# Numerators and denominators of linear attention from one product of 132 columns

**Trace summary.** One profiled execution on the slowest core, in us unless ns is written; L12 is line 12 of the kernel. 1 busy time (PEld: TensorE's weight loads), 2 busy tenths in 40 slices (PEclk: granted clock), 3 DMA queues, 4 the chain that ended last, 5 costly groups with the idle time before them and its releaser, 6 DMA issues.

```text
span 3136.6 us, 32673 instructions
## 1 busy us (share of the span) xinstructions
PE 2618.2 (83%) x12590; PEld 2219.4 (71%) x12590; DVE 1100.0 (35%) x2538; ACT 426.8 (14%) x751; POOL 1469.3 (47%) x1003
## 2 busy tenths in 40 slices
PE   0058867998997999999994888589999978898698
PEld 0058766877876888888883877478888867776476
DVE  3097973223223220001115000243446345433432
ACT  0000101111111000000000333210002221111222
POOL 2377777777778777777773666572000000000000
PEclk9996767999998999999996999899999989888899
DMA  9966663445443576666663899744434322222000
GB/s 363 352 194 204 203 190 30 74 58 86 67 57 54 105 191 150 150 147 157 152 132 102 302 299 299 188 75 111 111 108 141 101 79 89 82 82 62 31 17 25
DMA packets 238697, 424.93 MB, mean 135 GB/s; under 512 B 136897, under 2 KB 156234, under 8 KB 222666
## 3 DMA queue, kind: packets, MB, share of 16 engines
q1 hardware_dynamic: 108874, 364.30, 37.4%
q0 software_dynamic: 129696, 58.87, 14.6%
HBM read 366.03 MB, written 97.03 MB: 148 GB/s over the span
## 4 chain that ended last, share of the span: by engine, by line
PE 70%; DVE 16%; DMA 5%; another core or an unknown queue 3%; ACT 2%; issue 2%; SPq 1%; POOL 0%; DVEq 0%; POOLq 0%; ACTq 0%
PE PS L909 24%; PE PS L878 9%; PE PS L1002 7%; PE PS L730 7%; PE PS L718 6%; DMA big<-in_L_experts 4%; PE PS L738 3%; PE PS L1078 3%; PE PS L711 2%; PE PS L962 2%; DVE hid L1245 2%; PE PS L840 2%; PE PS L970 2%; PE PS L805 2%
## 5 line engine op out<-in xcount | busy, mean ns | idle before, releaser
L909 PE MATMUL PS<-big,hid 125*125 125x256 f32 x3750 | 831.2, 383 | 0.5 <-ACT big L659 0.5
L489 POOL DMA_INDIRECT weight_cells<-wts,addr x416 | 666.2, 1602 | 302.8 <-issue 148.0
L909 PEld LDWEIGHTS PS<-big,hid 125*125 125x125 f32 x3750 | 708.7, 190 | 111.7 <-ACT big L659 1.3
L489 POOL DMA_INDIRECT count_cells<-cnt,addr x416 | 658.7, 1583 | 208.9 <-issue 141.6
L840 PE MATMUL PS<-hid,big 128*128 128x32 f32 x832 | 145.4, 347 | 186.8 <-DMA cols<-in_L_cols 102.2
L878 PE MATMUL PS<-big,hid 125*125 125x256 f32 x1250 | 286.4, 390 | 0.3 <-DVE big L1332 0.3
L840 PEld LDWEIGHTS PS<-hid,big 128*128 128x128 f32 x832 | 145.1, 273 | 190.0 <-DMA cols<-in_L_cols 102.4
L878 PEld LDWEIGHTS PS<-big,hid 125*125 125x125 f32 x1250 | 241.2, 195 | 38.0 <-DVE big L1332 0.7
L962 PE MATMUL PS<-hid,big 128*128 128x128 f32 x1024 | 129.9, 281 | 32.8 <-DMA big<-in_L_experts 32.8
L962 PEld LDWEIGHTS PS<-hid,big 128*128 128x128 f32 x1024 | 121.8, 195 | 40.0 <-issue 39.8
L1002 PE MATMUL PS<-big,hid 125*125 125x257 f32 x630 | 144.9, 383 | 0.7 <-DMA hid<-count_cells 0.3
(11 more groups left out here) (276 smaller groups left out, 3029.2 us busy)
## 6 DMA issues: line engine op xcount, KB each, us to landing
big<-in_L_experts SPq DMA_DIRECT2D x64, 1026.0 KB, 7.6
hid<-weight_cells SPq DMA_DIRECT2D x100, 500.0 KB, 3.6
weight_cells<-big POOLq DMA_DIRECT2D x25, 1562.5 KB, 38.6
count_cells<-zero_strip SPq DMA_DIRECT2D x25, 1562.5 KB, 8.4
hid<-weight_cells SPq DMA_DIRECT2D x125, 312.5 KB, 2.9
hid<-weight_cells SPq DMA_DIRECT2D x50, 562.5 KB, 3.9
big<-keys SPq DMA_DIRECT2D x26, 1024.0 KB, 4.7
hid<-count_cells SPq DMA_DIRECT2D x50, 500.0 KB, 3.5
```

The source lines that it names most:

```text
L489: g.indirect_dma_start(to, bass.IndirectOffsetOnAxis(ap=addr[:, j:j + 1], axis=0), value[:, j:j + 1], None, compute_op=ALU.add).then_inc(S ...
L909: ins = T.matmul(bank(HB0 + q % HBN)[0:TP, 0:D], ring(k % RING, CHW)[0:TP, (d - lo) * TP:(d - lo + 1) * TP], HOP_IN[h][:, d, 0:D], start=( ...
```

**Timings so far.**

| what | value |
|---|---|
| median of 3 runs | 3144.57 us (3134.63 to 3144.91) |
| the profiled execution | 3138.38 us, span 3136.6 us |
| mean granted TensorE clock | 0.921 |
| TensorE products (PE) | 2618.2 us busy, 83% of the span |
| TensorE weight loads (PEld) | 2219.4 us, 71% |
| VectorE (DVE) | 1100.0 us, 35% |
| ScalarE (ACT) | 426.8 us, 14% |
| GpSimd (POOL) | 1469.3 us, 47% |
| chain that ended last, by engine | PE 70%, DVE 16%, DMA 5% |

**Computes.**

```python
q_phi = _phi(q)                                   # (nodes, 8 heads, 32)
k_phi = _phi(k)
kv = jnp.einsum('blhd,blhe->bhde', k_phi, v)      # one 32x32 matrix for each head
k_sum = k_phi.sum(axis=1)
z = 1.0 / (jnp.einsum('blhd,bhd->blh', q_phi, k_sum) + 1e-06)
out = jnp.einsum('blhd,bhde,blh->blhe', q_phi, kv, z)
```

**Patch.**

`dens` is gone and `kvbd`'s 132 columns are now one product. Each product's 132 output columns lie side by side: tiles 0 to 2 of half k in bank 1 + 2k, tiles 3 and 4 in bank 2 + 2k. VectorE adds the small constant to the denominators in two instructions (one for each group of tiles) and multiplies in four (two for each half).

```diff
         upper = ps[0:TP, BT * D:2 * BT * D].rearrange("p (s f) -> p s f", s=BT)
-        dens = ps[0:TP, 0:BT * 8].rearrange("p (s k c) -> p s k c", s=BT, k=2)
+        NUM = P + 4
+        GROUPS = ((0, 3), (3, 2))
+
+        def num_of(k, s0, n):
+
+            b = 1 + 2 * k + s0 // 3
+            return bank(b)[0:TP, s0 % 3 * NUM:(s0 % 3 + n) * NUM].rearrange("p (s c) -> p s c", s=n)
+
+        def den_of(s0, n):
+            both = ps[0:TP, 512:512 + 2048].rearrange("p (k g x) -> p k g x", k=2, g=2)[:, :, s0 // 3, 0:n * NUM]
+            return both.rearrange("p k (s c) -> p k s c", s=n)[:, :, :, P:NUM]
...
                 for s in range(BT):
                     for k in range(2):
-                        T.matmul(upper[:, s, k * P:(k + 1) * P], pT[:, k, s, :], kvbd[:, k, 0:P], start=True, stop=True)
-                        ins = T.matmul(dens[:, s, k, :], pT[:, k, s, :], kvbd[:, k, P:P + 4], start=True, stop=True)
+                        ins = T.matmul(num_of(k, s, 1)[:, 0, :], pT[:, k, s, :], kvbd[:, k, 0:NUM], start=True, stop=True)
                 ins.then_inc(S("m2_num"), 1)
...
                 dve.wait_ge(S("m2_num"), q + 1)
-                link(V.tensor_scalar(zt[:, :, :, :], dens, 1e-6, None, ALU.add))
+                for s0, n in GROUPS:
+                    ins = V.tensor_scalar(zt[:, s0:s0 + n, :, :].rearrange("p s k c -> p k s c"), den_of(s0, n), 1e-6, None, ALU.add)
+                link(ins)
                 link(V.reciprocal(zt[:, :, :, :], zt[:, :, :, :]))
                 for k in range(2):
-                    ins = V.tensor_tensor(r5[:, :, k * P:(k + 1) * P].rearrange("p s (h c) -> p s h c", h=4),
-                                          upper[:, :, k * P:(k + 1) * P].rearrange("p s (h c) -> p s h c", h=4),
-                                          zt[:, :, k, :].unsqueeze(3).broadcast_to([TP, BT, 4, 32]), ALU.mult)
+                    for s0, n in GROUPS:
+                        ins = V.tensor_tensor(r5[:, s0:s0 + n, k * P:(k + 1) * P].rearrange("p s (h c) -> p s h c", h=4),
+                                              num_of(k, s0, n)[:, :, 0:P].rearrange("p s (h c) -> p s h c", h=4),
+                                              zt[:, s0:s0 + n, k, :].unsqueeze(3).broadcast_to([TP, n, 4, 32]), ALU.mult)
```

**Forecast.** TensorE was taken to bound the kernel where the change acts. Ten stages at 2.15 us give 21.5 us, plus perhaps 2 us in the first group, less 4.5 us for VectorE: 19 us, to 3125.5 us, range 3113 to 3138 us.

**Effect.** The kernel now needs 1.1% less time.

The changed kernel takes 3102.95 us (median of 6 runs, 3102.14 to 3107.37) beside 3137.55 us for the kernel before (median of 6, 3134.63 to 3144.91). The ratio is 0.9893, interval 0.9879 to 0.9907: 1.07% faster, 34.6 us by the medians. The profiled execution took 3107.37 us, its span is 3105.6 us, the mean granted clock 0.924.

The account below looks back on a forecast made before the run.

Parts of the forecast that it names:

- That TensorE bounds the kernel there, and that a thin product costs about as much as one of 128 columns: Numerator stage, both layers: TensorE 83% busy, weight load sets a 4-column product's length; dropping ten of twenty saves 2.15 us.
- That the slow clock outlasts the stage as long as before, so that the gain in layer 1 is 2.15 us a stage again: Layer 1, stage after a pause: other work replaces removed work at clock 0.50, gain 2.15 us; taken as likelier.
- The case that the prediction priced at 3115 us: Layer 1: the full 4.2 us of each 8.5 us low-clock stage is gained, giving 3115 us.
- That layer 0's groups at the high clock gain 2.15 us each: Layer 0, numerator stage at the higher clock: 4.39 us falls to an estimated 2.25 us, 2.15 us less.
- That the first group of layer 0, all at the low clock, gains 2 us more: Layer 0, first group, slow clock throughout: perhaps 2 us gained beyond the 2.15 us a stage.
- That VectorE's three more instructions cost 0.45 us a group: VectorE's denominators and multiplications: three more instructions at 0.15 us each, 0.45 us, which TensorE waits for before its next transposes.
- The other side, that VectorE's longer chain sets every step and brings more idle time and low clock: Both layers: VectorE's chain, 0.45 us longer, sets following steps, TensorE idles more; about 3150 us; chance of slower 4%.

**Why the time fell by 34.6 us and not by 19.**

The main cause: in each of ten stages the kernel made ten products of only 4 columns, and these cost twice, once by their own length and once by the low clock of TensorE that went with them. The run that shows the second: with every thin product replaced by one of 132 columns, so with just as many products, as many weight loads and more columns, the kernel took 3120.85 us where with the thin products in the same layout it took 3143.88 us. In layer 1's last group TensorE then worked for 6.1 us at the low level from the start of the stage on, and not for 13.5. The change takes both costs away.

**The starting point.** The forecast of 3125.5 us was a gain of 19 us on 3144.57 us, the median of three runs of the kernel before. Six runs gave 3137.55 us. Of the 22.6 us between forecast and measurement 7.0 come from this, and 15.6 from the gain itself.

**That TensorE bounds the kernel there, and that a thin product costs about as much as one of 128 columns: right.** At the high clock a stage of twenty products lasted 4.39 us and one of ten lasts 2.35 us. The saving is 2.04 us, where 2.15 us was forecast. An instruction took 4.39 / 40 = 0.11 us on average, and with every thin product replaced by one of 132 columns the stage took hardly more, 4.60 us. The Trainium skill ("TensorE: Matmul & The Clock Gate", section "LDWEIGHTS (loading the stationary operand)") says that a weight load lasts by the columns of the weights, divided by 1.2 for nanoseconds. That is an estimate of 104 ns for 125 columns, and at the high clock the trace agrees. At the low clock an instruction of the stage took 8.49 / 40 = 0.21 us, twice as long.

**That the slow clock outlasts the stage as long as before, so that the gain in layer 1 is 2.15 us a stage again: wrong. This is the step that failed.** The forecast took it that work which leaves the slow stretch is replaced there by other work. In the last group the stage went from 8.49 to 3.89 us, and the 74 instructions behind it from 18.59 to 16.17 us, all at the high clock. The slow stretch was not moved onto other work but ended earlier: 7.0 us for that group, against 2.15. Granted clock in the 10 us behind the stage: 0.78 before, 1.00 after. With twenty wide products it was 1.00 too, with the pause ahead of the stage unchanged at 8.1 us; with thin products in the new layout it was 0.76. So it is the thin products that brought the late rise, not the number of products, the pause or the layout. It was so in each of the four groups that have a pause ahead of the stage: together they had about 64 us at the low level with thin products, 32 with twenty wide ones, and 22 with ten. Over the five groups layer 1 came out 25.2 us shorter where about 11 less VectorE's cost had been forecast. The case that the prediction priced at 3115 us, 4.2 us a stage, was closer but still too small a gain, as it left the hop behind the stage at the low clock.

The same page of the Trainium skill, section "What's actually happening", says that the clock is set "based on how busy the PE has been recently". This case shows that busy time as the profile counts it is not enough to tell: in the stage before, from 2845 to 2855 us, TensorE was busy for 9.25 of 10 us, and the granted clock was 0.50. Why thin products do not bring the clock up as wide ones do was not measured.

**That layer 0's groups at the high clock gain 2.15 us each: mis-sized.** From the third to the fourth group it was 3.47 us: 2.04 in the stage, 1.01 in the ten transposes behind it, 0.58 in the work after these, less 0.1 for VectorE, which is 3.5. Taken from one group's last transposes before feed-forward to the next one's, groups 2 to 5 gained 7.0, 3.5, 3.4 and 2.9 us; in the second the clock before had fallen within the stage, which went from 6.58 to 2.35 us. Before, the clock fell in the third and fourth group some 9 us behind the thin products (0.60 from 742.8 to 747.0 us); after, it does not fall there (1.00). The forecast had read the clock of the stage alone and had put the work behind it at nothing. This dip is less settled than that of layer 1. With twenty wide products it was back in the third group, the transposes taking 2.35 us, and that kernel gained only 4.0 us over layer 0's groups 2 to 5 where the changed one gained 16.8. Of the 12.8 us between them 9.0 are length (4.60 less 2.35 us in four stages); no run isolates the other 3.8. So in layer 0 it is not shown that wide products alone keep the clock up.

**That the first group of layer 0, all at the low clock, gains 2 us more: right in the stage.** It went from 8.49 to 4.15 us. At the end of the group only 0.4 us of lead was left in the two traces, because the one after had come to this group 5.9 us late, for a cause ahead of any changed instruction.

**That VectorE's three more instructions cost 0.45 us a group: too high.** Before and after differ by 9.48 - 9.37 = 0.11 us from the end of the stage to the transposes that wait for VectorE. The two short instructions take 0.25 us together, where the one before took 0.19, and the four multiplications 1.68 us where two took 1.56. With the new layout and VectorE's instructions but the thin products kept, the kernel took 0.9997 of its time before (0.9974 to 1.002).

**The other side, that VectorE's longer chain sets every step and brings more idle time and low clock: did not happen.** The clock did react to the change, but in the other direction.

**What was given back.** Of the 17.2 us lead at the end of layer 0's groups, 2.4 us went at once: TensorE now reaches partial sums whose weights GpSimd has only just scattered. GpSimd starts its last weight scatter at 1005.0 us before and at 1006.3 us after, so it did not move forward with TensorE's work. The wait was not there before, and is 2.44 us after; with layer 0 alone changed it is 8.56 us in the profiled execution. The chain after runs back through this wait, and so the page shows GpSimd with 16% of it. Another 5.4 us went in the stretch with the first layer's experts and 2.8 us behind it. In that stretch TensorE was busy for 272.8 us instead of 267.0 with the same work, at a granted clock of 0.86 instead of 0.89: what was lost there is time at the low clock. With layer 0 alone changed, which comes to the experts 10.5 us ahead, the stretch is longer by 6.6 us (269.9 us busy, 0.87), and more waiting for the experts' weights comes with it; with layer 1 alone changed it is longer by 0.8 us. With the products made twice it is shorter by 2.9 us, but that kernel comes to the experts only 0.9 us ahead. Why the clock is lower there when TensorE comes earlier no run isolates, and it stays open.

**How far the two costs are told apart.** Twenty products, half of them thin, against twenty wide ones, measured side by side: 23.0 us. Twenty wide against ten wide, measured at different times: 0.9922 - 0.9893 = 0.29%, 9 us, with intervals of 0.25% and 0.14% to either side; the profiled executions give 16.8 us, and length alone, at the high clock, would be 10 x (4.60 - 2.35) = 22.5 us. By the medians of the first pair the clock is 23.0 of 34.6 us, more than half. The runs of one kernel scatter by up to 24 us, so the exact share is not shown.

**What to carry to other kernels.**

A product with few columns behind a full weight load is not small: it costs the load, and here a row of them behind a pause held TensorE at the low clock for the work that followed as well. Append such columns to a wide product with the same weights, even where its output then has to be laid out anew and read in more pieces. When a change shortens a stage at the low clock, read the granted clock of the stretch behind it as well, and price three cases: the slow stretch keeps its length, keeps its work, or ends early.

**What was not expected of the hardware.**

- TensorE could be busy for 9.25 of 10 us and still be granted 0.50 for the whole window, while it alternated products of 128 and 4 columns. In the same place with the new layout and the same 128 and 4 columns it was busy for 13.54 us without a gap, all at 0.50; with twenty products of 132 columns the level rose after 6.12 us of such work.
- Making each product of 4 columns, and each of 128, one of 132 made the kernel 23.0 us faster (3143.88 to 3120.85 us).
- In layer 0's second group before, the clock fell in the middle of the stage, with no pause inside it and one of only 1.88 us ahead of it: of its ten pairs of products, those up to about 602.6 us ran at 0.44 us a pair and those from then on at 0.85 us. This is that stage in two windows:

```profile
600.70:602.60 1.90, 1.88 (x17) 1.88 (x18) 0.00 (x0) 0.00 (x0) 1.54 (x1) 1.00 0.46 88
602.60:607.30 4.70, 4.70 (x25) 4.70 (x25) 0.00 (x0) 0.00 (x0) 4.08 (x3) 0.52 0.29 0
```
